# Beta on the diagonal: by VectorE in the adjacency tiles instead of by TensorE, and all bias additions in one block

**Profiler page.** One profiled execution on the slowest core, in us unless ns is written; L12 is line 12 of the kernel. 1 busy time (PEld: TensorE's weight loads), 2 busy tenths in 40 slices (PEclk: granted clock), 3 DMA queues, 4 the chain that ended last, 5 costly groups with the idle time before them and its releaser, 6 DMA issues.

```text
span 312.2 us, 3854 instructions; the slowest of 8 cores (307.1 to 312.2 us)
## 1 busy us (share of the span) xinstructions
PE 292.3 (94%) x1179; PEld 201.5 (65%) x1179; DVE 255.2 (82%) x373; ACT 185.8 (60%) x277; POOL 235.0 (75%) x163
## 2 busy tenths in 40 slices
PE   7689979869999999999999999999999999999991
PEld 7334345537686757886687658866887668766541
DVE  1487955899899995999989995999999978994734
ACT  4275611571787554897369735976498746954631
POOL 3375850698688498997999999999999999950302
PEclk9979999968999999999999999999999999999997
DMA  6999999964998869999799977999899999940000
GB/s 157 372 258 395 205 323 350 316 242 142 275 275 306 295 218 270 185 335 288 240 282 304 286 301 131 332 325 369 252 175 347 299 287 262 322 202 0 0 0 34
DMA packets 19027, 77.72 MB, mean 249 GB/s; under 512 B 2240, under 2 KB 2880, under 8 KB 15808
## 3 DMA queue, kind: packets, MB, share of 16 engines
q1 hardware_dynamic: 17424, 72.23, 73.9%
q10 hardware_dynamic: 1584, 5.26, 7.1%
HBM read 77.22 MB, written 0.26 MB: 248 GB/s over the span
## 4 chain that ended last, share of the span: by engine, by line
PE 46%; DMA 20%; POOL 18%; DVE 7%; SPq 3%; issue 2%; ACT 2%; POOLq 0%; DVEq 0%; ACTq 0%
DMA adj<-in_adj_t 15%; POOL tile_lo L1057 13%; PE agg_ps L446 8%; PE agg_ps L433 7%; PE gate_agg_ps L537 7%; PE agg_ps L429 6%; PE agg_ps L430 6%; DMA x<-in_x 5%; DVE deg_ps L865 3%; POOL x L1050 1%; POOL ve_sb L1034 1%; SPq L392 1%; PE scr L492 1%; ACT tile_hi L669 1%; PE scr L480 1%
## 5 line engine op out<-in xcount | busy, mean ns | idle before, releaser
L1057 POOL TENSOR_TENSOR tile_lo<-adj,tile_hi 128x1024 fp32r<-128x1024 f32 x69 | 176.0, 2578 | 25.1 <-ACT tile_hi L669 24.8
L865 DVE TENSOR_TENSOR deg_ps<-deg_ps,adj 128x1024 f32<-128x1024 f32 x112 | 137.4, 1227 | 10.6 <-DMA adj<-in_adj_t 4.0
L669 ACT ACTIVATE tile_hi<-adj 128x1024 fp32r<-128x1024 f32 x89 | 92.4, 1054 | 45.3 <-DMA adj<-in_adj_t 25.0
L446 PE MATMUL agg_ps<-adj,msg 128*128 128x512 f32 x148 | 70.7, 619 | 5.7 <-ACT msg L655 3.3
L433 PE MATMUL agg_ps<-tile_lo,h_hi 128*128 128x512 f32 x178 | 70.9, 398 | 4.9 <-POOL tile_lo L1057 4.9
L429 PE MATMUL agg_ps<-tile_hi,h_hi 128*128 128x512 f32 x178 | 74.9, 421 | 0.0
L430 PE MATMUL agg_ps<-tile_hi,h_lo 128*128 128x512 f32 x178 | 69.7, 391 | 0.0
L446 PEld LDWEIGHTS agg_ps<-adj,msg 128*128 128x128 f32 x148 | 28.4, 198 | 37.8 <-issue 33.3
L433 PEld LDWEIGHTS agg_ps<-tile_lo,h_hi 128*128 128x128 f32 x178 | 33.6, 189 | 14.7 <-POOL tile_lo L1057 7.8
L429 PEld LDWEIGHTS agg_ps<-tile_hi,h_hi 128*128 128x128 f32 x178 | 33.7, 189 | 8.4 <-issue 2.6
L430 PEld LDWEIGHTS agg_ps<-tile_hi,h_lo 128*128 128x128 f32 x178 | 33.7, 189 | 8.4 <-issue 2.2
(11 more groups left out here) (116 smaller groups left out, 341.3 us busy)
## 6 DMA issues: line engine op xcount, KB each, us to landing
adj<-in_adj_t SPq DMA_DIRECT2D x80, 512.0 KB, 12.0
adj<-in_adj_t SPq DMA_DIRECT2D x25, 1024.0 KB, 12.7
gate_adj<-in_adj_t ACTq DMA_DIRECT2D x10, 512.0 KB, 10.9
x<-in_x SPq DMA_DIRECT2D x8, 256.0 KB, 11.4
gate_adj<-in_adj_t SPq DMA_DIRECT2D x2, 512.0 KB, 7.6
w_sb<-in_weights SPq DMA_DIRECT2D x1, 320.0 KB, 16.9
out<-node_a SPq DMA_DIRECT2D x2, 128.0 KB, 1.7
rows_sb<-in_rows SPq DMA_DIRECT2D x1, 192.5 KB, 8.9
```

Of the source, the lines that this page charges most:

```text
L446: mm = pe.matmul(dst, msg[:, c, :], adj_unit(b, k)[:, i, :], start=start, stop=stop)
L669: act.activation(tile_hi[:, tile_slot(unit), :, :], adj_unit(b, k), ACT.Copy).then_inc(hi_ready, 1)
L865: dve.tensor_tensor(deg_ps[:, :, :], deg_ps[:, :, :], here, ALU.add).then_inc(deg_added, 1)
L1057: pool.tensor_tensor(tile_lo[:, s, :, :], adj_unit(b, k), tile_hi[:, s, :, :].bitcast(F32), ALU.subtract).then_inc(lo_pool_ready, 1)
```

**Starting point.**

- median of 3 runs: 317.16 us (316.68 to 318.36)
- the profiled execution's own time: 314.4 us
- its span on the slowest core: 312.2 us
- TensorE busy: 292.3 us, 94%
- VectorE busy: 255.2 us, 82%
- GpSimd busy: 235.0 us, 75%
- ScalarE busy: 185.8 us, 60%
- DMA, mean over the span: 249 GB/s
- chain that ended last: PE 46%, DMA 20%, POOL 18%, DVE 7%

**Reference program.**

```python
h = relu(layernorm(x))
inv_deg = 1.0 / (sum(adj, axis=1) + beta)
agg = adj @ h + beta[:, None] * h
x = x + inv_deg[:, None] * agg @ kernel + bias          # layer 0, all 4096 nodes
h = relu(layernorm(x))
messages = h @ W_msg + b_msg
q = messages @ W_q;  k = messages @ W_k
gates = sigmoid(q @ k.T / sqrt(128) + gate_bias) * adj * adj
u = relu(concat([h, gates @ messages]) @ W_upd + b_upd)
out = x + layernorm(u) * ln_gamma + ln_beta             # layer 1, own 512 nodes
```

**Modification.** Beta is added into the adjacency tile itself. For blocks 1 to 7 the units 2b and 2b + 1 hold the block's diagonal; these two are now native. VectorE adds the diagonal matrix to the two 128x128 squares of such a unit, one unit ahead of its place, in one instruction of 128x256; TensorE and the degree sum wait for it. The four matmuls stay in block 0 alone, and the first matmul of later blocks clears the sums instead. The degrees then hold beta already, so `inverse_degrees` only takes the reciprocal. ScalarE fills the diagonal of blocks 2 to 7 in the block itself, at unit 1. The number of native units in each block is as before (16, 8, 5, then 2), but they stand elsewhere. GpSimd does all eight bias additions in block 1, at its native units.

```diff
@@ -34,13 +34,16 @@

-NATIVE = {b: (14, 15) for b in range(BLOCKS)}
+NATIVE = {}
 NATIVE[0] = tuple(range(UNITS))
 NATIVE[1] = (0, 1, 2, 3, 6, 9, 14, 15)
-NATIVE[2] = (4, 8, 12, 14, 15)
+NATIVE[2] = (4, 5, 8, 12, 15)
+for _b in range(3, BLOCKS):
+    NATIVE[_b] = (2 * _b, 2 * _b + 1)

 LO_ON_VECTOR_GATED = (3, 7, 11)
 LO_ON_VECTOR = (5, 10)
+DIAGONAL_AHEAD = 1


 GROUPS = QUADS
@@ -75,9 +78,9 @@
 (ACT_SUMS, ACT_RELU, ACT_TURNED, ACT_MSG, ACT_MSG_OUT, ACT_OWN, ACT_Q_HI) = 3, 11, 14, 16, 18, 19, 21
 (DVE_DEG, DVE_RESIDUAL, DVE_MSGT_LO, DVE_Q_LO) = 0, 5, 17, 20
 POOL_RSTD = 7
-POOL_BIAS = 3
+POOL_BIAS = (0, 1, 2, 3, 6, 9, 14, 15)
 DVE_OWN = 15
-ACT_DIAGONAL = 8
+ACT_FIRST_DIAGONAL, ACT_DIAGONAL = 8, 1

 ACT_LOAD = (3, 5)
 ACT_SQUARE = (9, 12)
@@ -111,7 +114,8 @@

 SPLIT = [(b, k) for b in range(BLOCKS) for k in range(UNITS) if not native(b, k)]
 NATIVES = [(b, k) for b in range(BLOCKS) for k in range(UNITS) if native(b, k)]
-LO_VECTOR = [(b, k) for b, k in SPLIT if k in (LO_ON_VECTOR if gated(b) is None else LO_ON_VECTOR_GATED)]
+LO_VECTOR = [(b, k) for b, k in SPLIT
+             if k in [v + native(b, v) for v in (LO_ON_VECTOR if gated(b) is None else LO_ON_VECTOR_GATED)]]
 LO_POOL = [u for u in SPLIT if u not in LO_VECTOR]
 DEG_OPS = UNITS - 1

@@ -210,6 +214,7 @@
         g_lo_ready = sem("g_lo_ready")
         diagonal_ready = sem("diagonal_ready")
         diagonal_used = sem("diagonal_used")
+        diagonal_added = sem("diagonal_added")
         degrees_summed = sem("degrees_summed")
         deg_added = sem("deg_added")
         deg_done = sem("deg_done")
@@ -284,6 +289,14 @@
                     arrivals[ring_place] = arrivals.get(ring_place, 0) + 1
                 landed_count[b, k] = ring_place, 16 * arrivals[ring_place]

+        def own_pair(b, k):
+
+            return b > 0 and k // 2 == b
+
+        def diagonals_added(b, k):
+
+            return PAIR * (b - 1) + k % 2 + 1
+
         def adj_unit(b, k):
             if kept(b, k):
                 return gate_adj[:, k * PAIR:(k + 1) * PAIR, :]
@@ -438,10 +451,12 @@
                 unit = (b, k)
                 for i in range(PAIR):
                     c = k * PAIR + i
-                    start, stop = False, c == CHUNKS - 1
+                    start, stop = b > 0 and c == 0, c == CHUNKS - 1
                     if native(b, k):
                         if i == 0:
                             adj_ready(pe, b, k)
+                            if own_pair(b, k):
+                                pe.wait_ge(diagonal_added, diagonals_added(b, k))
                             pe.wait_ge(h_ready, group_of(c) + 1)
                         mm = pe.matmul(dst, msg[:, c, :], adj_unit(b, k)[:, i, :], start=start, stop=stop)
                     else:
@@ -454,15 +469,12 @@
                                             start, stop, (lambda: wait_lo(pe, unit)) if i == 0 else None)
                 mm.then_inc(native_used if native(b, k) else split_used, 1)

-            def add_diagonal(b):
-
-                if b >= 2:
-                    pe.wait_ge(msg_ready, b - 1)
-                pe.wait_ge(diagonal_ready, b + 1)
-                pe.wait_ge(h_ready, group_of(b * QUAD) + 1)
+            def first_diagonal():
+
+                pe.wait_ge(diagonal_ready, 1)
+                pe.wait_ge(h_ready, 1)
                 for a in range(QUAD):
-                    mm = pe.matmul(sub(agg_ps[:, b % 2, :], a), msg[:, b * QUAD + a, :], diagonal[:, a, :], start=a == 0,
-                                   stop=False)
+                    mm = pe.matmul(sub(agg_ps[:, 0, :], a), msg[:, a, :], diagonal[:, a, :], start=a == 0, stop=False)
                 mm.then_inc(diagonal_used, 1)

             def project(e):
@@ -595,8 +607,10 @@
                 pe.matmul(scr[:, 0:P], ident[:, :], ident[:, :], start=True, stop=True)
             for b in range(BLOCKS):
                 for k in range(UNITS):
-                    if k == 0:
-                        add_diagonal(b)
+                    if k == 0 and b == 0:
+                        first_diagonal()
+                    if k == 0 and b >= 2:
+                        pe.wait_ge(msg_ready, b - 1)
                     neighbour_sums(b, k)
                     if b == 1 and k == PE_G:
                         pe.wait_ge(w_landed, 16)
@@ -670,8 +684,10 @@

             def set_diagonal(b):

-                if b:
-                    act.wait_ge(diagonal_used, b)
+                if b == 1:
+                    act.wait_ge(diagonal_used, 1)
+                if b > 1:
+                    act.wait_ge(diagonal_added, PAIR * (b - 1))
                 for a in range(QUAD):
                     c = b * QUAD + a
                     scale_op = act.activation(diagonal[:, a, :], ident[:, :], ACT.Identity, scale=cols_sb[:, c:c + 1])
@@ -769,8 +785,10 @@
             for b in range(BLOCKS):
                 for k in range(UNITS):
                     adj_hi(b, k)
-                    if k == ACT_DIAGONAL and b < LAST:
-                        set_diagonal(b + 1)
+                    if b == 0 and k == ACT_FIRST_DIAGONAL:
+                        set_diagonal(1)
+                    if b > 1 and k == ACT_DIAGONAL:
+                        set_diagonal(b)
                     for e, place in epilogues(b, k):
                         epilogue(e, place)
                     if k in ACT_LOAD and gated(b):
@@ -848,6 +866,17 @@
                 dve.wait_ge(x_landed[g], 16)
                 layer_stats([x1[:, GROUP_START[g] + n, :] for n in range(GROUP_SIZE[g])], g, ln_group(g))

+            def add_diagonal(b, k):
+
+                adj_ready(dve, b, k)
+                dve.wait_ge(diagonal_ready, b + 1)
+                half = k % 2
+                own = adj_unit(b, k).rearrange("p i w -> p (i w)")
+                here = bass.AP(tensor=own.tensor, offset=own.offset + half * PAIR * P,
+                               ap=[own.ap[0], [W + P, PAIR], [1, P]])
+                dve.tensor_tensor(here, here, diagonal[:, half * PAIR:(half + 1) * PAIR, :],
+                                  ALU.add).then_inc(diagonal_added, 1)
+
             def add_degrees(b, k):

                 if k == 0:
@@ -855,6 +884,8 @@
                 if k == 1:
                     adj_ready(dve, b, 0)
                 adj_ready(dve, b, k)
+                if own_pair(b, k):
+                    dve.wait_ge(diagonal_added, diagonals_added(b, k))
                 here = adj_unit(b, k)
                 if k == 1:
                     if b:
@@ -881,10 +912,11 @@

             def inverse_degrees(e, sums):

-                dve.tensor_tensor(inv_deg[:, :], sums, cols_sb[:, e * QUAD:(e + 1) * QUAD],
-                                  ALU.add).then_inc(degrees_summed, 1)
-                dve.wait_ge(degrees_summed, e + 1)
-                dve.reciprocal(inv_deg[:, :], inv_deg[:, :]).then_inc(inv_ready, 1)
+                if e == 0:
+                    dve.tensor_tensor(inv_deg[:, :], sums, cols_sb[:, 0:QUAD], ALU.add).then_inc(degrees_summed, 1)
+                    dve.wait_ge(degrees_summed, 1)
+                    sums = inv_deg[:, :]
+                dve.reciprocal(inv_deg[:, :], sums).then_inc(inv_ready, 1)
                 dve.wait_ge(inv_ready, e + 1)

             def residual(e):
@@ -947,6 +979,8 @@
                 for k in range(UNITS):
                     if (b, k) in LO_VECTOR:
                         part_lo(b, k)
+                    if own_pair(b, k + DIAGONAL_AHEAD):
+                        add_diagonal(b, k + DIAGONAL_AHEAD)
                     if b and k == DVE_DEG:
                         finish_degrees(b - 1)
                     add_degrees(b, k)
@@ -1068,8 +1102,8 @@
                 for k in range(UNITS):
                     if (b, k) in LO_POOL:
                         adj_lo(b, k)
-                    if k == POOL_BIAS:
-                        add_bias(b)
+                    if b == 1 and k in POOL_BIAS:
+                        add_bias(POOL_BIAS.index(k))
                     if b > 0 and k == POOL_RSTD:
                         normaliser(LN_FIRST + b - 1, LN_BLOCK)
             for half in range(2):
```

**Estimate beforehand.** The prediction took TensorE to bound the kernel where the change acts, with GpSimd close behind. From 317.2 us it took 5.3 for the diagonal matmuls and added 0.3 for losses: 312.2 us, range 309.3 to 315.8.

**Outcome.** The edit cost 3.0% of the run time.

With the change the kernel takes 326.01 us (median of 4 runs, 325.02 to 327.63) against 316.92 us for the kernel before in the same runs. The ratio is 1.0298, 95% interval 1.0256 to 1.0341: slower by 3%.

What follows compares the result with a forecast made beforehand.

Steps and rivals of the forecast that it cites:

- the price of an addition: VectorE's two added 128x256 additions per block: estimated 0.31 us each, 0.6 us a block, from 1.227 us for 128x1024.
- The room on VectorE: VectorE was said to have about 2 us of room in 35 for the additions' 0.6 us a block.
- No wait for the diagonal: VectorE runs units ahead of TensorE, so no wait for the diagonal was expected, only some 0.2 us lost.
- The diagonal matmuls taken out: Eight matmul instructions, 0.89 us, leave each of seven blocks; six blocks count, saving 5.3 us; block 1's is hidden behind transfers.
- The native units that "only move": Native units change places but keep their number in each block; no cost was counted for this.
- the DMA: DMA, at 0.93 of its time, must speed up 2.7%, just fitting below 1; could keep back some tenths of a us.
- the relief of GpSimd: GpSimd drops one bias, 2.24 us, from each of blocks 2 to 7, so it doesn't become the new limit.
- The clump of biases, the named way to slower: In block 1, four added biases could hold TensorE 7.1 us, ending near 319 us; slower by over 0.5% had chance 0.08.

**Why the prediction was wrong.**

The change moved the beta term from small TensorE matmuls to 14 VectorE additions in the adjacency tiles, moved the native units to each block's own pairs, and gathered GpSimd's bias additions in block 1. The forecast was 312.2 us, faster; measured were 326.01 us against 316.92, slower by 3%.

**The main cause.** The 14 additions have two operands in SBUF, and in these traces VectorE waits with such an instruction until the GpSimd instruction in flight ends. They took 1.38 us each, 19.3 us in all, where the bare work is about 0.4 us, and they cost 3.5%, 11 us. Three kernels show it from three sides. Without the additions the ratio to the kernel before is 0.9946; with one operand taken from PSUM instead it is 1.0016, at 0.416 us each; with only 14 such additions put into the kernel before, their result unused, it is 1.0319 at 1.245 us each. Narrowed to an eighth of the columns they still took 1.12 us each and the ratio stayed at 1.0241. The Trainium skill, "SBUF — State Buffer", section "Who interferes with whom", states that a VectorE instruction with two SBUF inputs contends with a GpSimd instruction that reads SBUF, and one with at most one SBUF input, outside certain modes, does not. The traces agree: 2.14 us for an addition under a GpSimd instruction, 0.39 us beside an idle GpSimd, and 0.41 us under one with the operand in PSUM.

**Where the time went.** Each row below is one profile and gives the median of its eight cores, in us. A block runs from one copy of the sums by ScalarE to the next, and the end from the last copy to the end of the span.

| kernel | block 2 | block 5 | the end |
|---|---|---|---|
| before | 33.3 | 33.3 | 58.9 |
| the change | 40.3 | 35.3 | 61.1 |
| the change, additions narrowed to 128x32 | 40.0 | 35.0 | 61.1 |
| the change, one bias in each block | 40.0 | 35.5 | 59.5 |
| the change without the additions | 31.8 | 34.0 | 58.8 |
| the change, one operand in PSUM | 33.9 | 33.3 | 58.8 |
| before, with 14 unused additions | 41.0 | 34.6 | 61.3 |
| before, with the new native places | 33.3 | 35.3 | 58.9 |

The medians of the eight spans are 309.5 us before and 321.1 with the change. Of the difference the change lost 7.0 us in block 2, and nothing in blocks 3, 4 and 6 together, though VectorE was busy 34.0 of 35 us from 175 us on. The new native places show the 2.0 us of block 5 by themselves. So VectorE wasn't a limit all along; it came late above all at one costly place. In block 2, behind the additions, its own lo part ahead of a gate product (the product of the gates and the adjacency) met GpSimd's and took 3.1 us instead of 1.2. TensorE waited for that product for 3.8 to 4.4 us on the eight cores, and on the slowest it resumed at a granted clock of 0.50 (1.2 GHz), which it kept until about 115 us and which cost an estimated 2.2 us more. The four kernels whose additions have two operands in SBUF have 32 profiled cores: 30 show the long lo part and a TensorE wait of 3.4 to 4.4 us. The other two, and all 32 cores of the four other kernels, show 1.2 us and a wait of at most 0.8 us. The 2.2 us at the end go with the additions too, but were not followed to their waits.

**The step that failed: the price of an addition.** The prediction estimated 0.31 us for 128x256 from the 1.227 us of the degree sums at 128x1024, and put the loss from the additions at some 0.2 us. They took 1.38 us each and cost 11 us. That row was of the wrong kind: a degree sum has one operand in SBUF and one in PSUM. The page of the kernel before held the right row, VectorE's lo parts, with both operands in SBUF and the same size:

```profile
L879 DVE TENSOR_TENSOR tile_lo<-adj,tile_hi 128x1024 fp32r<-128x1024 f32 x20 | 36.0, 1802 | 2.1 <-ACT tile_hi L669 2.0
```

It averages 1.80 us where the degree sums take 1.23, and single ones in that kernel's timeline take 1.21 and 3.44 us. The excess is a wait that doesn't shrink with the size, so scaling by columns was the second error; even undisturbed, a quarter of the size took 0.41 us and not 0.31. GpSimd was busy 33.03 of 35 us in one stretch before, so meetings were to be expected: 8 of the 14 additions took 1.44 to 2.62 us on the slowest core.

**The room on VectorE.** The "about 2 us of room in 35" is what the row says (33.09 busy), but two additions bring 2.76 us to a block, not 0.6. In block 2 they took 4.83 us on the slowest core, and the block 6 us more than before on the same core.

**No wait for the diagonal.** This held. No wait of TensorE for an addition appears in the changed kernel's trace, and with PSUM operands the same dependence and the bare work together cost no more than the 0.7% between 0.9946 and 1.0016. The harm came by another way: VectorE's later work slipped, and TensorE waited 4.38 us for one gate product.

**The diagonal matmuls taken out.** The forecast gave them 5.3 us. With the additions absent the change stands at 0.9946, and the old kernel with only the new native places at 1.0092. The ratio of the two, 0.9855, is 1.5% or 4.6 us, if the effects simply add: removing the matmuls, with the moved biases and diagonal fills, was worth about what was said. It is not split further, and what the DMA and the relief of GpSimd did by themselves was not tested.

**The native units that "only move".** This missed too. Put at the new places alone, they made the kernel slower by 0.9% (0.63 to 1.21%), 2.9 us. Its profile shows the loss in blocks 5 and 6 (35.3 and 33.9 us against 33.3 and 33.2); why was not settled. So even with free additions the change would have won 0.5%, and with PSUM operands it came out even.

**The clump of biases, the named way to slower.** It wasn't what happened. With the biases put back, one in each block, the ratio was 1.0316 against 1.0298.

**What to carry to other kernels.**

Price a new VectorE instruction from a row with the same kinds of operands, SBUF or PSUM, and not only the same function; where GpSimd is nearly always busy, add to each one with two SBUF operands a wait of up to one GpSimd instruction, whatever its size. Compare the mean of such a group with its shortest one: the gap is a wait that the profile counts as busy. And ask what the delayed engine does next: most of this loss came at one place, where a second wait on VectorE made TensorE stand and then run at the lower clock. If a small correction must go to VectorE beside a busy GpSimd, bring one operand from PSUM.

**What the runs showed of the hardware.**

The additions left GpSimd's own instructions as they were: its lo parts took 2.588 us on the mean with them and 2.578 without. The wait fell on VectorE, whose lo parts rose from 1.802 to 2.140 us as well (42.8 us in all, against 36.0; 38.6 in the changed kernel without the additions). GpSimd can be the one that waits too. With the operand in PSUM, a GpSimd lo part that began at 85.21 us took 3.36 us, where the median of that kernel's is 2.40; VectorE's lo part from 83.02 to 86.33 us was in flight. An addition that met GpSimd never took longer than 2.63 us on any profiled core, even where GpSimd's instructions stood back to back: it got its turn after the one in flight. An addition of 128x32, 0.16 us when alone, took up to 2.38 us.
